# A graph layer on one core: 20 instead of 24 tiles taken straight from x, and the table's last quads in groups of their own

## The diff under test

Twenty edge tiles are gathered from `x` instead of 24, so five raw quads follow the 13 table quads, and 762 tiles are gathered from the table. The quads are grouped anew: the last three of the table (10, 11, 12) form one group, the first raw quad one, the others pairs; before, quad 12 shared a group with the first raw quad. TensorE projects quad 12 before it turns the first raw quad, ScalarE evicts quad 12 before it takes the root for the raw quads and centres them, VectorE centres the last group of the table before it takes the statistics of raw tiles. VectorE and ScalarE share the centring of all quads, GpSimd has none. VectorE's preparation of the marks (`first_marks`) stands ahead of the last table group's centring instead of behind all node work. A semaphore's name that is no longer used is dropped.

```diff
--- before.py
+++ after.py
@@ -47,7 +47,7 @@
 PACK = 512 // HROW
 BUFS = 3
 QUAD = 4
-RAW = 24
+RAW = 20
 
 
 def gnn_program(nc, x, src_t, dst_t, dst_runs, half_marks, tile_marks, dst_line, edge, w_src, w_dst, w_edge,
@@ -296,7 +296,11 @@
         order_at = chunks - 4
         table_quads = len(quad)
 
-        together = [[0], [1]] + [list(range(b, min(b + 2, len(quads_all)))) for b in range(2, len(quads_all), 2)]
+        first_raw = table_quads
+        table_groups = [[0], [1]] + [[b, b + 1] for b in range(2, first_raw - 3, 2)] + [list(range(first_raw - 3, first_raw))]
+        raw_groups = [[first_raw]] + [list(range(b, min(b + 2, len(quads_all)))) for b in range(first_raw + 1, len(quads_all), 2)]
+        together = table_groups + raw_groups
+        assert [b for some in together for b in some] == list(range(len(quads_all)))
         group_of = {b: g for g, some in enumerate(together) for b in some}
 
         def group_cells(g):
@@ -305,11 +309,7 @@
 
         def mine(who, b):
 
-            if b < table_quads or b >= table_quads + 3:
-                shares = {"v": (0, 1), "a": (2, 3), "g": ()}
-            else:
-                shares = {"v": (0,), "a": (1,), "g": (2, 3)}
-            return [j for j in shares[who] if j < len(quads_all[b])]
+            return [j for j in {"v": (0, 1), "a": (2, 3)}[who] if j < len(quads_all[b])]
 
         def raw_rows(t):
             c, k = divmod(t - node_tiles, TILES)
@@ -539,14 +539,6 @@
                     for k in range(raw_tiles(c)):
                         raw_gather(c * TILES + k)
 
-            for b, some in enumerate(quads_all):
-                if mine("g", b):
-                    g_.wait_ge(S["shift_ready"], group_of[b] + 1)
-                    wait(g_, S["n_turned"], b - 1)
-                    for j in mine("g", b):
-                        last = g_.tensor_scalar(normal[:, b % 2, j, :], cell_in(some[j]), moments[:, some[j], 0:1],
-                                                spread[:, 2, some[j]:some[j] + 1], ALU.subtract, ALU.mult)
-                    last.then_inc(S["normed_g"], 1)
             g_.wait_ge(S["table_out"], 16 * (len(quad) + 1))
 
             def step(c, i, q):
@@ -599,7 +591,7 @@
 
             def node_turn(b):
                 some = quads_all[b]
-                for who in "vag":
+                for who in "va":
                     if mine(who, b):
                         pe.wait_ge(S["normed_" + who], sum(len(mine(who, o)) > 0 for o in range(b + 1)))
                 wait(pe, S["ht_ready"], b - 1)
@@ -631,10 +623,13 @@
 
             node_turn(0)
             for b in range(1, len(quads_all)):
+                if b == first_raw:
+                    node_project(b - 1)
                 node_turn(b)
                 if b == 1:
                     pe.wait_ge(S["w_ready"], 1)
-                node_project(b - 1)
+                if b != first_raw:
+                    node_project(b - 1)
             node_project(len(quads_all) - 1)
 
             def turn(c, i, q, m):
@@ -835,14 +830,26 @@
                     act.activation(cells_out(two), both[:, 0:len(two), 0:NROW], ACT.Copy
                                    ).then_inc(S["node_rows"], len(two))
 
-            for b in range(len(quads_all)):
-                if b + 1 < len(quads_all):
-                    node_center(b + 1)
-                    g = group_of[b + 1]
-                    if b + 1 == together[g][-1] and g + 1 < len(together):
-                        node_std(g + 1)
+            def node_next(b):
+                node_center(b)
+                g = group_of[b]
+                if b == together[g][-1] and g + 1 < len(together) and together[g + 1][0] != first_raw:
+                    node_std(g + 1)
+
+            for b in range(first_raw):
+                if b + 1 < first_raw:
+                    node_next(b + 1)
                 node_relu(b)
                 if b:
+                    node_rows(b - 1)
+            node_rows(first_raw - 1)
+            node_std(group_of[first_raw])
+            node_next(first_raw)
+            for b in range(first_raw, len(quads_all)):
+                if b + 1 < len(quads_all):
+                    node_next(b + 1)
+                node_relu(b)
+                if b > first_raw:
                     node_rows(b - 1)
             node_rows(len(quads_all) - 1)
 
@@ -990,11 +997,7 @@
                 for b in together[g]:
                     node_center(b)
 
-            for g in range(1, len(together)):
-                for b in together[g]:
-                    node_stats(b)
-                node_group(g - 1)
-            node_group(len(together) - 1)
+            last_of_table = len(table_groups) - 1
 
             def first_marks():
 
@@ -1002,8 +1005,16 @@
                 v.tensor_tensor(rel[:, :].rearrange("p (u t) -> p u t", t=HALF),
                                 dst_sb[:, :].rearrange("p (u t) -> p u t", t=HALF),
                                 bc(hm_i[:, 0, :], 2, HALF), ALU.subtract).then_inc(S["rel_ready"], 1)
-                v.wait_ge(S["consts_done"], 10)
-                v.wait_ge(S["rel_ready"], 1)
+
+            for g in range(1, len(together)):
+                for b in together[g]:
+                    node_stats(b)
+                if g != last_of_table + 1:
+                    node_group(g - 1)
+                if g == last_of_table:
+                    first_marks()
+                    node_group(g)
+            node_group(len(together) - 1)
 
             def carry_marks():
 
@@ -1268,7 +1279,8 @@
                 part = xn[:, some[0]:some[-1] + 1, :].rearrange("p t f -> p (t f)")
                 v.tensor_tensor(part, agg_ps[b % 2][:, 0:len(some) * P], part, ALU.add).then_inc(S["base_added"], 1)
 
-            first_marks()
+            v.wait_ge(S["consts_done"], 10)
+            v.wait_ge(S["rel_ready"], 1)
             v.wait_ge(S["table_out"], 16 * (len(quad) + 1))
             one_hot(0, 0, 0, 0)
             one_hot(0, 0, 0, 1)
```

More of the change, by code:

```diff
@@ L218, in gnn_program @@
             ident_zero ident_done iota_done consts_done zero_done eps_set w_turned w_ready w_step
-            node_bn node_mv std_ready inv_ready shift_ready normed_v normed_a normed_g n_turned ht_ready n_proj node_rows b_proj
+            node_bn node_mv std_ready inv_ready shift_ready normed_v normed_a n_turned ht_ready n_proj node_rows b_proj
             parts_step parts_ready base_added table_out base_out fill_out
```

## The computation

```python
h = jnp.maximum(_layernorm(x, axis=-1), 0.0)            # x: 6250 x 128
h_src = (h @ W_src.T).reshape(n, H, D)                  # H = 4, D = 32
h_dst = (h @ W_dst.T).reshape(n, H, D)
e_src = jnp.einsum('nhd,hd->nh', h_src, attn_src)
e_dst = jnp.einsum('nhd,hd->nh', h_dst, attn_dst)
a = edge_softmax(leaky_relu(e_src[src] + e_dst[dst]), dst)       # 100000 edges, sorted by dst
h_neigh = segment_sum(a[:, :, None] * h_src[src], dst)
h_edge = (edge_attr @ W_edge.T).reshape(-1, H, D)
e_edge = jnp.einsum('ehd,hd->eh', h_edge, attn_edge)
a2 = edge_softmax(leaky_relu(e_edge + e_dst[dst]), dst)
return x + (h_dst + h_neigh + segment_sum(a2[:, :, None] * h_edge, dst)).reshape(n, H * D)
```

## Where the time went without the edit

| | before |
|---|---|
| median of 3 runs | 1017.82 us (1017.07 to 1019.2) |
| the profiled execution | 1016.27 us, its span 1014.4 us |
| busy: PE, DVE, ACT, POOL | 894.2, 796.4, 347.5, 747.4 us |
| the chain that ended last, by engine | POOL 50%, issue 19%, PE 16%, DVE 9% |
| gathers from x (L531), from the table (L560) | 24, 758 |

### Profiler output for the unedited kernel

One profiled execution on the slowest core, in us unless ns is written; L12 is line 12 of the kernel. 1 busy time (PEld: TensorE's weight loads), 2 busy tenths in 40 slices (PEclk: granted clock), 3 DMA queues, 4 the chain that ended last, 5 costly groups with the idle time before them and its releaser, 6 DMA issues.

```text
span 1014.4 us, 21888 instructions
## 1 busy us (share of the span) xinstructions
PE 894.2 (88%) x5608; PEld 748.5 (74%) x5608; DVE 796.4 (79%) x2177; ACT 347.5 (34%) x793; POOL 747.4 (74%) x797
## 2 busy tenths in 40 slices
PE   5889899999999988888998899889898988898897
PEld 4787777787877777766776777677677867776686
DVE  7787788888888777867787777777677867777886
ACT  6942233343323323322342333233322322332231
POOL 6777777777777777777777777777777777777770
PEclk9999999999999999999999999999989999999999
DMA  9769454454544444543454454345444544444430
GB/s 260 235 187 323 140 160 133 122 170 117 168 122 135 154 118 125 165 117 115 133 157 116 117 155 135 115 120 161 126 115 127 164 117 117 141 149 115 119 77 20
DMA packets 116188, 143.67 MB, mean 142 GB/s; under 512 B 39872, under 2 KB 97104, under 8 KB 109888
## 3 DMA queue, kind: packets, MB, share of 16 engines
q1 hardware_dynamic: 90704, 88.99, 27.6%
q0 software_dynamic: 25024, 54.35, 20.8%
q10 hardware_dynamic: 432, 0.00, 0.0%
HBM read 126.80 MB, written 16.46 MB: 141 GB/s over the span
## 4 chain that ended last, share of the span: by engine, by line
POOL 50%; issue 19%; PE 16%; DVE 9%; SPq 2%; DMA 1%; ACT 1%; POOLq 0%; DVEq 0%; ACTq 0%
POOL rows L560 48%; PE proj_ps L657 6%; PE agg_ps L708 6%; POOL rows L531 2%; PE turn_ps L645 1%; SPq L432 1%; SPq L431 1%; PE agg_ps L718 1%; DVE msg L1133 1%; DVE msg L1130 1%; DVE wt_ps L1214 1%; DVE run_max L1215 1%; PE agg_ps L628 1%; DVE wt_ps L1181 1%; DVE run_max L1182 1%
## 5 line engine op out<-in xcount | busy, mean ns | idle before, releaser
L560 POOL DMA_INDIRECT rows<-table,idx x758 | 717.7, 947 | 232.0 <-issue 229.8
L708 PE MATMUL agg_ps<-msg,hot_memory 128*128 128x264 f32 x1564 | 412.9, 404 | 0.6 <-DVE xn L1269 0.6
L708 PEld LDWEIGHTS agg_ps<-msg,hot_memory 128*128 128x128 f32 x1564 | 291.5, 199 | 43.7 <-DVE xn L1269 0.8
L657 PE MATMUL proj_ps<-w_edge_t,xe 128*128 128x132 f32 x1564 | 271.2, 310 | 0.2 <-ACT turned L853 0.2
L657 PEld LDWEIGHTS proj_ps<-w_edge_t,xe 128*128 128x128 f32 x1564 | 239.9, 191 | 12.8 <-ACT turned L853 0.5
L853 ACT ACTIVATE turned<-turn_ps 128x512 bf16<-128x512 f32 x196 | 116.7, 596 | 352.2 <-PE turn_ps L645 343.7
L865 ACT ACTIVATE he<-proj_ps 128x432 f32<-128x432 f32 (+1 forms) x293 | 138.6, 490 | 104.4 <-PE proj_ps L658 104.3
L658 PE MATMUL proj_ps<-window,turned 128*128 128x12 bf16 x782 | 133.7, 171 | 0.0
L645 PE MATMUL turn_ps<-ident,hot_memory 128*128 128x128 f32 x782 | 126.2, 285 | 0.0
L1041 DVE TENSOR_TENSOR hot_memory<-wt_ps,rel 128x1024 f32<-128x1024 f32 x98 | 118.9, 1215 | 0.1
L1133 DVE TENSOR_TENSOR msg<-he,wt_ps 128x1024 f32<-128x1024 f32 (+1 forms) x100 | 118.8, 1188 | 0.0
(11 more groups left out here) (137 smaller groups left out, 854.6 us busy)
## 6 DMA issues: line engine op xcount, KB each, us to landing
xe<-edge SPq DMA_DIRECT2D x49, 1024.0 KB
rows<-table,idx POOLq DMA_INDIRECT x758
runs<-dst_runs SPq DMA_DIRECT2D x49, 192.0 KB
base_rows<-base SPq DMA_DIRECT2D x98, 64.0 KB
out<-result SPq DMA_DIRECT2D x94, 64.0 KB
table<-hot_memory SPq DMA_DIRECT2D x12, 272.0 KB
base<-xn SPq DMA_DIRECT2D x3, 1024.0 KB, 10.6
out<-xn SPq DMA_DIRECT2D x3, 1024.0 KB
```

Of the source, the lines that this page charges most:

```text
L560: g_.indirect_dma_start(out=rows[0:held, q, t, :], out_offset=None, in_=table[:, :], in_offset=bass.IndirectOffsetOnAxis(ap=idx[0:held, id ...
L657: pe.matmul(proj_ps[n % 2][:, o:o + ROW], xe[:, q, t, :], w_edge_t[:, :], start=True, stop=True)
L708: pe.matmul(agg_ps[s][:, 0:G * GC], hot[:, q, t, :], msg[:, t, :, :].rearrange("p g k -> p (g k)"), start=(t == s * HALF), stop=False)
```

## A guess before measuring

GpSimd's back-to-back gather issue was taken to bound the kernel almost throughout. +5.0 for four gathers, -2.5 for the earlier start, less the 0.29 us wait, gave +2.2 us: 1020.0 us, range 1018.2 to 1021.6.

## On the chip

Run time stayed within half a per cent, up by 0.29%.

The change made the kernel slower by 0.29%: 1020.5 us (median of 14 runs) against 1018.13 us (14 runs of before beside them), a ratio of 1.0029 with a 95% interval of 1.0020 to 1.0037. The profiled execution took 1020.05 us, its span 1018.2 us. That span is 3.8 us above the one of before, more than the medians differ, because the profiled execution of before was one of its quicker ones (1016.27 us).

The account below looks back on a forecast made before the run.

Parts of the forecast that it names:

- four gathers moved behind the table: GpSimd's gather stream: four raw gathers that ran during a wait now follow the table, 4 x 1.25 = 5.0 us more.
- an earlier table: End of the table stage: the last table store lands sooner, so the first table gather starts 2.5 us earlier.
- a wait that goes away: GpSimd's gap before 113.25 us: its 0.29 us of waiting is no longer met by a later gather stream.
- GpSimd's centring: Before the table gathers: it ends at 40.29, then GpSimd waits 1.01 us for the table; removing it alone buys nothing.
- the start of the table gathers: First table gather on GpSimd: claimed at 38.8 us instead of 41.30, 2.5 us earlier.
- the last eviction: ScalarE's eviction of the table's last quad: claimed at 36.4 us, where it was 38.60 to 38.88.
- the landing behind it: Table's last store after ScalarE's last eviction: claimed to land 2.4 us behind, as before, at 38.8 us.
- The early chunks: Other engines' first chunks: fewer raw tiles help them, but those engines have slack later, so nothing was counted.

## Looking back

### Why the prediction was right

The forecast was +2.2 us from three terms: four gathers moved behind the table, +5.0; an earlier table, -2.5; a wait that goes away, -0.29. Measured were +2.4 us by the medians and 0.29% by the ratio, 3.0 us (0.20 to 0.37%).

**The main cause: four gathers more behind the table, on an engine that never stops.** GpSimd issues one gather every 1.25 us from the moment that the table has landed to almost the end. Before the change 24 of the 782 gathers ran while the table was being made and cost nothing; after it 20 did, and GpSimd then waited 9.89 us for the table with nothing to do. Runs that changed the number alone show the price, where no chunk buffer stops the stream. "New order" stands here for all of the change but the number of tiles: the groups, the table's last quads ahead of all raw quads, no centring on GpSimd. With 16 tiles instead of 20 in the new order the kernel took 0.49% more, 5.0 us. With 20 instead of 24 in the old order it took 0.32% more (ratio 1.0032 to before, 1.0022 to 1.0043), where the first table gather also came 0.9 us earlier, and with GpSimd's centring away on both sides 0.60% more. From 24 to 20 in the new order the time stayed the same (1.0031 and 1.0029), since with 24 the stream waited 3.98 us for a buffer (below). By the profiles of before and after, first gather -0.83 us, four gathers +5.0, the 0.29 us wait gone: +3.9. The last gather begins 3.49 us later, at 992.67 instead of 989.18; the other 0.4 us are in the gathers' own times (721.1 us for 762 of them, 717.7 for 758). Of the 3.49 us, 0.52 are a delay of the profiled execution that the change does not make (next paragraph). That leaves 3.0 us, the measured 0.29%.

**The step that was mis-sized: the start of the table gathers.** It was put 2.5 us earlier (38.8), from a last eviction at 36.4 and a landing 2.4 us behind it. In the profile it came 0.83 us earlier (40.47), from an eviction that ended at 37.10 and a landing of 3.37 us. Part of the gap is the profiled execution's own: TensorE's turn of quad 11, ahead of all that the change moves, stands at 33.73 us instead of 33.21, and quad 1's turn was late by as much (13.77 instead of 13.24). Counted from quad 11's turn, the last eviction ended 2.30 us earlier, near the 2.5 that were forecast, and the first gather began 1.35 us earlier. So the eviction was forecast well, and the term that was mis-sized is the landing behind it: 3.37 us instead of the 2.42 of before. It was taken over from a store that stood alone, and the store that now ends last is no longer alone. SyncE's queue issued the last two stores of the table like this before the change:

```profile
36.85 0.37 SPq L413 DMA_DIRECT2D table<-hot_memory  x1
...
38.90 0.35 SPq L413 DMA_DIRECT2D table<-hot_memory  x1
```

and after it like this (the second line has both, the third the small one by itself):

```profile
35.89 0.37 SPq L413 DMA_DIRECT2D table<-hot_memory  x1
36.95 0.96 SPq L413 DMA_DIRECT2D table<-hot_memory  x2
...
37.36 0.55 SPq L413 DMA_DIRECT2D table<-hot_memory  x1
```

The 272 KB store of quad 11 is issued at 36.95, no earlier than before (36.85), and the 68 KB one of quad 12 follows at once. Of the 0.95 us, 0.24 pass while SyncE still issues quad 11's store: the small one is issued 0.26 us after its eviction has ended, before it was 0.02. The rest passes behind that, where the small store's data stand in line. In a run that held back the 1 MB edge load which follows these stores, the landing still took 3.31 us, so that load is not the reason; and there the DMA engines were busy for 0.99 of the time from 38.50 to 39.60, about what the two stores together take, while before they stood still for 0.6 us between the two. In the three kernels with the old order whose first gather waits for the table it begins 2.41 to 2.42 us after the last eviction has ended; in the four with the new order (24, 20 or 16 tiles, and one with a load moved) 3.31 to 3.40 us, and 4.23 with 24 tiles, for which the reason stays open. Moving quad 11's store was not tried.

That the time came nearer to the forecast than this term is in part luck: the start was 1.15 us too early in the forecast, and 0.4 us of that came back in the gathers' own times.

**GpSimd's centring, of which the prediction says that to remove it alone buys nothing.** This held: done alone it gave a ratio of 0.9991 (0.9977 to 1.0004). The reason given, that GpSimd waited for the table and not the table for GpSimd, was nearly all of it. TensorE turned the first raw quad, centred in part by GpSimd, ahead of the last table quad's projection, so the table did wait a little. With VectorE and ScalarE centring, that projection came 1.05 us earlier, counted from quad 11's turn, but ScalarE, which had work of the raw quads ahead of it, evicted it only 0.24 us earlier, and the first gather came 0.25 us earlier. What moves the start is the new order: with GpSimd's centring gone on both sides, the first gather begins 7.84 us behind quad 11's turn in the old order with 20 tiles and 6.74 in the new one, 1.1 us earlier (with 24 tiles 7.84 and 7.59).

**The early chunks, for which the prediction counted nothing because they have slack later.** This left out the second limit on the stream. A chunk's buffer is gathered into again only when the chunk three before it has its messages, and in the first 100 us that limit is near. Before the change the first gather of chunk 4 began at 92.99; the messages that free its buffer had ended at 92.15, and with the 0.77 us that GpSimd took in these traces from such a release to its next gather, it could have begun at 92.92. Almost nothing was spare. The new order makes the raw quads late:

```profile
38.70 0.92 PE L599 MATMUL turn_ps<-ident,normal 128*128 128x128 f32 x4 [2.04 <-DVE normal L975]
41.60 1.09 PE L599 MATMUL turn_ps<-ident,normal 128*128 128x128 f32 x4 [1.98 <-DVE normal L975]
```

These are the first two raw quads' turns on TensorE after the change. The pipe runs empty between the last table quad and the first raw one, and ScalarE evicts the first raw rows at 43.69, against 40.18 before and 39.19 with only GpSimd's centring gone (9.96, 6.97 and 6.74 us behind quad 11's turn). With 24 tiles the new order therefore costs by itself what it was not forecast to cost: ratio 1.0031, the last instruction of chunk 1's first messages at 94.51 instead of 90.94, and a wait of 3.98 us before chunk 4's gathers. With 20 tiles there is one raw quad less, that instruction comes at 92.94 (done at 94.16), the stream needs the buffer only at 96.95, and 2.0 us are to spare. So the two halves of the change each cost about 0.3% alone (1.0032 and 1.0031), and about as much together (1.0029): the fewer tiles remove the wait that the new order makes, and pay for it with the four gathers. So the early chunks did matter; the forecast came out without them only because 20 tiles leave those 2.0 us.

**What stayed open.** Whether the new order is better than the old one at 20 tiles: without GpSimd's centring it seems so (1.0029 against 1.0051, with intervals that nearly touch), with GpSimd's centring the old order is as good (1.0032). And whether the start gains the 0.95 us if quad 11's store is moved away from quad 12's.

### What to carry to other kernels

When one engine issues without a pause from some moment to the end, ask of every change there how much work stands behind that moment, and by how much the moment moves; work that fitted into a wait ahead of it was free, and pulling it behind costs its full price. An engine that then idles longer is not relieved, it is the bound waiting for its input. Before such a stream is shortened, look also for the second limit close behind the first (here the buffers of the first chunks, less than 0.1 us away), since a gain in one is taken by the other. And before the starts of two profiled executions are compared, look for the first place at which they differ: here half a microsecond stood there long before the change.

### What the runs showed that was not expected

TensorE's clock. In the kernel after, the granted clock fell to half, from 2.4 to 1.2 GHz, for the raw quads, and stayed at 1.00 in the same stretch of the kernel before. Windows of the kernel after (us, busy us and count of PE, PEld, DVE, ACT, POOL, granted clock, DMA share, GB/s):

```profile
38.00:39.00 1.00, 0.30 (x3) 0.33 (x4) 1.00 (x7) 0.80 (x3) 0.00 (x0) 0.95 1.02 305
39.00:41.00 2.00, 0.62 (x4) 0.22 (x2) 1.97 (x16) 0.38 (x1) 0.53 (x1) 0.50 1.00 246
41.00:43.00 2.00, 1.40 (x7) 1.43 (x8) 0.64 (x4) 2.00 (x7) 1.39 (x3) 0.50 0.93 359
43.00:45.00 2.00, 2.00 (x11) 2.00 (x11) 0.92 (x4) 1.22 (x4) 1.70 (x2) 0.50 0.76 143
```

and of the kernel with 20 tiles and the old order:

```profile
39.00:41.00 2.00, 2.00 (x19) 1.93 (x19) 1.14 (x5) 1.92 (x5) 1.59 (x2) 1.00 0.91 262
41.00:43.00 2.00, 1.90 (x16) 1.58 (x14) 1.91 (x3) 2.00 (x7) 1.62 (x1) 1.00 0.97 366
43.00:45.00 2.00, 1.92 (x15) 1.83 (x16) 1.41 (x2) 2.00 (x6) 1.61 (x2) 1.00 0.87 144
```

The turn of a raw quad takes 1.09 us at the lower level and 0.63 at the higher. All four kernels with the new order show the fall, none of the four with the old one. In all four TensorE was idle for 2.04 us before its first raw turn, and the clock had fallen before the second idle stretch or within its first 0.2 us (with the load moved, a mean of 0.64 from 40.00 to 40.50); with 16 tiles the whole first raw turn already ran at the lower level:

```profile
38.19 1.09 PE L598 MATMUL turn_ps<-ident,normal 128*128 128x128 f32 x4 [2.04 <-DVE normal L974]
```

But such an idle stretch alone did not bring it: the old order with 20 tiles idles 2.06 us before its first raw turn and keeps its clock. What makes the difference stayed open. In the kernel after, the clock is back at 1.00 in the window from 47 us on, when TensorE had been busy since 41.60. The Trainium skill, page "TensorE: Matmul & The Clock Gate", section "What's actually happening", says that the engine's default state is the throttled one and that activity releases it. The return after a full stretch agrees with that; the two idle stretches of about 2 us, one with a fall and one without, it does not tell apart. How much of the lateness of the raw quads is the clock and how much the empty pipe was not separated.

The 0.946 us that the profile gives a gather is not its transfer. The Trainium skill, page "Perfetto Trace Analysis", section "DMA Instruction — SWDGE (GPSIMD)", says that such an instruction ends in the profile when its descriptors are written, not when the data has moved. The trace agrees: in the first 60 us of before, a gather from x landed 3.3 us (median) after its issue, and the next one began 1.25 us after it. What the four tiles cost was the issue.
